# Norms of q and k finished at a step of their own, scatters gathered at three places of a batch, and the second sort beside the first scores

## The diff under test

A step `qn`, 14 ticks ahead of a batch, now finishes the norms of q and k on VectorE; before, the first transpose did, 12 ticks ahead. The rank step (`rk`) and the count (`ct`) come two ticks later. The scatters of the first half, five after each of the eight splits before, stand after the fourth (6), the sixth (6) and the last split (28) of the batches 6 and 7. The second half's sort has to be done by the fifth row block of the last attention instead of the first. `QST` and `KST` (48 KB of a partition) come first among the buffers that `Pb`, `F`, `G1` and `O` (48 KB) lie over, and the gathers of batch 1 and on wait for the last `wo`.

```diff
             at(base - 20 + r, ("qkv", b, r))
         at(base - 17, ("hf", b))
+        at(base - 14, ("qn", b))
         for r, n in enumerate((-12, -10, -7, -4)):
             at(base + n, ("qt", b, 2 * r), ("qt", b, 2 * r + 1), ("kt", b, r))
...
         at(base + 30, ("nd", b))
-        at(base + 33, ("rk", b))
+        at(base + 35, ("rk", b))
         if b % PER == PER - 1:
-            at(base + 35, ("ct", b // PER))
+            at(base + 37, ("ct", b // PER))
...
-    for n in range(-26, len(SPAN) + 17):
+    for n in range(-26, len(SPAN) + 18):
...
+        QST = hb("QST", [P, 2, NH, T], F32R)
+        KST = hb("KST", [P, 2, KV, T], F32R)
         wqkv = hb("wqkv", [P, 2 * D])
...
-        QST = hb("QST", [P, 2, NH, T], F32R)
-        KST = hb("KST", [P, 2, KV, T], F32R)
...
+            sent = 0
             for b in range(NB):
                 pool.wait_ge(qn_ready, HC * (b + 1))
                 for c in range(NC):
                     split(b, c)
                     if b > PER + 1:
-                        n = (b - PER - 2) * 40 + c * 5
-                        for m in range(n, n + 5):
-                            scatter(0, m // TILES, [m % TILES])
-            scatter(0, 2, range(80 - 2 * TILES, TILES))
+                        for _ in range({3: 6, 5: 6, 7: 28}.get(c, 0)):
+                            scatter(0, sent // TILES, [sent % TILES])
+                            sent += 1
+            scatter(0, 2, range(sent - 2 * TILES, TILES))
             for k in range(NT):
                 gather(0, k)
+            full(pool, ("wo", NB - 1, 1))
             for b in range(1, NB):
...
-                elif kind == "qt" and st[2] == 0:
+                elif kind == "qn":
                     finish("hf", st[1])
...
-                    if J == 0 and a == 0:
+                    if J == 4 and a == 0:
                         finish("st", HALVES - 1)
```

More of the change, by code:

```diff
@@ L890, in phase_b @@
                 order.append(("pv", b, r))
-        elif st[0] not in ("nf", "hf", "pre"):
+        elif st[0] not in ("nf", "hf", "qn", "pre"):
             order.append(st)
```

## The computation

```python
h = rmsnorm(x, norm_w)
q, k, v = h @ Wq, h @ Wk, h @ Wv              # 4, 2 and 2 heads of 32
q, k = l2norm(q), l2norm(k)                   # over each head
x = layernorm(x + (x + gate * (softmax(causal(q @ k.T * exp(log_t))) @ v) @ Wo))

def fff(x, node_w, node_b, w1, b1, w2, b2):   # every token goes to one of 16 leaves
    cur = 0
    for _ in range(4):
        cur = 2 * cur + 1 + (x . node_w[cur] + node_b[cur] >= 0)
    leaf = cur - 15
    return relu(x @ w1[leaf] + b1[leaf]) @ w2[leaf] + b2[leaf]

q, k, v = fff(x, *q_tree), fff(x, *k_tree), fff(x, *v_tree)
x = layernorm(x + softmax(q @ k.T / sqrt(128)) @ v)
```

## Baseline

| | before |
|---|---|
| time, median of 3 runs | 2806.76 us (2802.35 to 2807.29) |
| the profiled execution: time, span | 2805.48 us, 2803.6 us |
| granted TensorE clock, mean | 0.949 |
| busy: PE, PEld | 2501.4 us (89%), 1976.8 us (71%) |
| busy: DVE, ACT, POOL | 1894.9 us (68%), 1231.9 us (44%), 518.4 us (18%) |

### Its profile

How to read it: one execution, slowest core, us unless ns; L and a number is a source line. 1 busy time by engine, 2 the same in 40 slices (tenths; PEclk the granted TensorE clock), 3 DMA queues, 4 the chain that set the end, 5 groups by cost and what they waited for, 6 DMA issues and landing times. The chain is left out here.

```text
span 2803.6 us, 59995 instructions
## 1 busy us (share of the span) xinstructions
PE 2501.4 (89%) x21320; PEld 1976.8 (71%) x21320; DVE 1894.9 (68%) x6295; ACT 1231.9 (44%) x2417; POOL 518.4 (18%) x696
## 2 busy tenths in 40 slices
PE   4999999999999999999993698888777987798998
PEld 3888888888888888888882455545445665577776
DVE  5676676767677776776764687777856636554577
ACT  3444544445434454444541354444334543354443
POOL 2000000000000000000000111111064613777351
PEclk9999999999999999999997698999778999899999
DMA  2000000000000000000000000000022564477421
GB/s 93 2 25 25 25 25 1 25 26 25 26 1 25 25 25 8 19 26 25 9 5 27 10 9 1 9 9 9 9 76 74 165 170 124 122 217 215 131 52 32
DMA packets 168143, 135.35 MB, mean 48 GB/s; under 512 B 18785, under 2 KB 157153, under 8 KB 166369
## 3 DMA queue, kind: packets, MB, share of 16 engines
q1 hardware_dynamic: 151600, 105.40, 13.0%
q0 software_dynamic: 12288, 25.19, 3.0%
q10 hardware_dynamic: 4016, 1.38, 0.2%
HBM read 91.80 MB, written 58.98 MB: 54 GB/s over the span
## 5 line engine op out<-in xcount | busy, mean ns | idle before, releaser
L723 PE MATMUL bank<-V,PT 128*128 128x65 f32 x2048 | 255.9, 278 | 0.0
L1167 ACT ACTIVATE b_PTb<-bank,b_scal 128x512 f32<-128x512 f32 x288 | 186.1, 691 | 139.0 <-PE bank L1588 78.6
L723 PEld LDWEIGHTS bank<-V,PT 128*128 128x128 f32 x2048 | 238.2, 191 | 8.8
L1413 DVE TENSOR_REDUCE b_MX<-bank 128x1 f32<-128x512 f32 (+3 forms) x304 | 194.6, 657 | 64.6 <-PE bank L1564 36.7
L350 ACT ACTIVATE AOT<-bank 128x512 f32<-128x512 f32 x128 | 77.2, 603 | 359.6 <-PE bank L740 359.6
L332 ACT ACTIVATE tmp<-bank 128x512 f32<-128x512 f32 x264 | 166.1, 651 | 141.8 <-PE bank L681 141.8
L1103 POOL DMA_INDIRECT b_G<-sorted_out,b_POS x192 | 184.4, 961 | 226.8 <-DMA sorted_out<-b_OB 150.3
L274 POOL TENSOR_TENSOR hlo<-hT,hhi 128x512 fp32r<-128x512 f32 x17 | 27.2, 1598 | 980.6 <-ACTq L323 980.6
L1093 POOL DMA_INDIRECT sorted_in<-b_Y,b_POS x192 | 187.2, 975 | 56.2 <-issue 56.2
L551 DVE TENSOR_TENSOR PT<-bank,mask 128x512 f32<-128x512 f32 x256 | 164.2, 683 | 12.3 <-PE bank L706 12.3
L1198 ACT ACTIVATE b_Pb<-bank,b_nb 128x512 f32<-128x512 f32 x128 | 86.9, 683 | 177.9 <-DVE b_nb L1481 177.9
(11 more groups left out here) (254 smaller groups left out, 5979.1 us busy)
## 6 DMA issues: line engine op xcount, KB each, us to landing
b_WB<-c_leaves SPq DMA_DIRECT2D x288, 97.0 KB
sorted_in<-c_zero SPq DMA_DIRECT2D x96, 192.0 KB, 3.4
b_XB<-sorted_in SPq DMA_DIRECT2D x72, 256.0 KB, 3.5
sorted_out<-b_OB SPq DMA_DIRECT2D x72, 256.0 KB
xl<-L_attn_x SPq DMA_DIRECT2D x17, 256.0 KB, 2.9
x_mid<-xo SPq DMA_DIRECT2D x17, 256.0 KB, 2.0
b_X<-x_mid SPq DMA_DIRECT2D x8, 512.0 KB, 4.0
out<-b_O SPq DMA_DIRECT2D x16, 256.0 KB, 2.7
```

The source lines that it names most:

```text
L723: ins = pe.matmul(ps[h][:, j * W:(j + 1) * W], PT[:, (2 * p + h) % 4, j, :], V[:, s % 2, 8 * half + 2 * j + h, :], start=False, stop=True, ...
L1167: freed(st, act.activation(PTb[:, n % NPT, :], full(act, st)[:, :], ACT.Exp, scale=scal[:, 2:3]))
L1413: freed(st, dve.tensor_reduce(mine[:, part, h:h + heads], ps, AX.X, ALU.max))
```

## A guess before measuring

TensorE sets the pace in the second layer's attention, waiting above all for GpSimd's split of q and k. Scatters 25, norms 25, rank 10 and clock 5 us sum to 65, shaded to 55: 2752 us, between 2712 and 2788.

## Measured

New time over old: 0.976, so faster.

The kernel after takes 2736.93 us (median of 3 runs, 2735.37 to 2742.27) against 2806.76 us before. The ratio is 0.976, with a 95% interval of 0.9735 to 0.9786: 70 us are gone.

A forecast was written before the change was run, and what follows sets the result against it.

The forecast's parts named there:

- the clock's term: Second layer's attention: matmuls behind shortened waits run a little faster; only 5 us counted, since VectorE is then the next limit.
- The scatters: Last two batches of the second layer's attention: scatters removed between the first four splits, some 25 of 40 us waiting goes.
- The norms two ticks earlier: Second layer's attention: norms finished before the transposes halve each first wait, 3.5 us in seven batches, 25 us.
- The rank two ticks later: Second layer's attention: the moved rank step loses most of its 19.3 us of waiting, about 10 us after overlap.
- 10 us taken off for overlap: Whole change: the 65 us sum of the terms was shaded to 55 us for overlap.
- Nothing from the woven sort: Second sort under first scores: removes an 11.97 us wait but gains nothing, as GpSimd's gathers and scatters make TensorE wait longer.
- The way to the other side: Forced norms hold VectorE up, 5 us more in eight batches, no gain from scatters, ending at 2847 us; slower given 0.04.

## Looking back

### Why the prediction was right, and which terms were off

The forecast was 2752 us, between 2712 and 2788, and the measured time is 2736.93 us. The largest single cause of the gain is the move of the scatters: with it alone the kernel took 2772.21 us for 2802.96, 31 us less, and with the scatters alone put back into the new kernel it took 2770.56 us for 2736.93, 34 us more. The norms' step alone gave 16 us and the later rank alone 16 us. The ratios of the three single changes are 0.9888, 0.9942 and 0.993; their product is 0.976, the ratio of the whole. The woven sort (the second half's sort beside the first scores) has no share that these runs can tell from nothing. The new places of the buffers and the wait of the later gathers were not run alone; the product leaves nothing for them.

The mechanism was right, and the size of the clock's term was wrong. The forecast had 60 us of waits, shaded to 50, and 5 us of faster matmuls. From the first split of the second layer's attention to the gathers of the last tree the profiled executions show 45.1 us less idle time of TensorE and 18.2 us less for the same matmuls. That the sum came out near is in part luck: the waits gave less than forecast and the clock three times more.

- **The scatters, forecast at 25 us of waits: right in mechanism, a little too large as a wait.** The forecast said that five scatters between two splits on GpSimd hold up the transposes of q in the last two batches. The trace shows it: a split of 1.4 us came every 7.85 us, since GpSimd works its list in order. With the scatters alone moved, TensorE's waits on the split fell by 21.1 us (67.9 to 46.8). The forecast put the 40 us of waits outside the batches from 1600 to 1960 us mostly with the last two batches, but 8.1 of them lay before 1600 us, where no scatters stand. The rest of the 31 us is the clock.
- **The clock, counted once at 5 us: the term that was mis-sized.** With the scatters alone moved, the same 594 matmuls between the first splits of batches 6 and 7 took 10.4 us less (79.85 to 69.42), at a granted clock of 0.93 for 0.79, beside a wait that fell by 14.0 us. The forecast looked behind the first waits of the batches without scatters, and there it was right: in the whole change the matmuls between the first splits of batches 1 and 6 took only 2.8 us less (340.1 to 337.3). The other 15.4 us came in the last two batches and up to the gathers. The forecast also took VectorE for the next limit, but between those splits of batches 6 and 7 VectorE is busy for 64.7 of 82.1 us and did not stop TensorE from running faster. The Trainium skill's page "TensorE: Matmul & The Clock Gate" (Part 1) says that a hardware block sets the clock by how busy the engine has been recently. The trace agrees: after waits of 7.03 and 6.75 us the product with V took 1.08 us, and 0.64 us some 6 us later.
- **The norms two ticks earlier, forecast at 3.5 us a batch, 25 us: right in kind, too large.** A first wait fell from 7.04 to 4.50 us, and the step alone gave 16 us. The forecast took half of the wait without a row for it. The trace of the kernel before had the number: only a reciprocal, a product and a maximum (1.75, 0.42 and 0.68 us) stood between the pieces of the norms, and only these could go behind, some 2.5 us a batch. Nor were there seven waits to shorten: batch 0's stayed at 7.8 us, and batch 1 had none. Some first waits fell to 3.34 us, but the part beyond 2.5 us is no gain: TensorE came to them later, after two products at the lower clock. The norms still start where the queue lets them, after a layer norm. The waits left over, 18.0 us in the four batches from 1600 to 1960 us where they were 28.3, are theirs.
- **The rank two ticks later, forecast at 10 us after overlap: right for the waits.** It gave 16 us alone. The wait for the routing, 19.7 us, is gone, and 11.5 us of waiting for maxima and the carry came in its place. All together TensorE was idle for 10.1 us less, and its matmuls took 5.0 us less, which the forecast did not count here.
- **10 us taken off for overlap: right for the waits, wrong for the sum.** The single changes took 21.6, 20.6 and 10.1 us of TensorE's idle time, 52.3 together, and the whole change 45.1, so 7 us do overlap. The matmuls went the other way: 9.7 us less, 2.7 more and 5.0 less, 12.0 less together, and 18.2 less in the whole. So the single gains in time, 31, 16 and 16 us, still add up: with the three changes together and the sort first, on the same chip, the kernel took 2741.58 us for 2802.96, 61 us less.
- **Nothing from the woven sort: borne out.** TensorE's wait of 12 us is gone, but the wait for the first scattered blocks of the second half is longer by nearly 4 us, some of the rest lies in other waits between (3.5 us for the last tree's gathers), and the blocks come at 2370.56 us where they come at 2370.30 with the sort first. GpSimd's chain, from the last tree's store through gathers and scatters, sets that point: it issues them one behind the other from 2285.44 us on. With the sort put first again the kernel took 2741.58 us, 4.7 us more by the medians of two sets of runs, but its profiled execution was 1.0 us shorter.
- **The way to the other side did not happen.** VectorE held up by the norms would show in TensorE's waits for row maxima, and those grew by 7 us with the rank moved alone and only from 10.1 to 11.4 us with the norms' step alone.

### What to carry to other kernels

An engine that both computes and issues indirect DMAs does them in its list's order, so put the DMAs behind the last piece of work that another engine waits for soon, and not evenly between the pieces. When a wait of TensorE is taken away, count the matmuls behind it as well: read their time at the granted clock of the stretch and at the clock of an undisturbed one. Before forecasting that an earlier `finish` shortens a wait, list what stands between the pieces of the work it finishes: here no more than that moved. And where a wait fell by more, look at the matmuls ahead of it: if they took longer, the wait only began later.

### What the runs showed of the hardware that was not expected

The clock cost about three quarters of what the waits did that lowered it: between the first splits of batches 6 and 7, with waits of 7.03, 6.75, 3.74 and 3.81 us, the granted clock was 0.79; with the scatters moved, and only the first of these waits left, it was 0.93, and the matmuls gave back 10.4 us beside 14.0 us of waiting. A reciprocal of 128 x 256 out of a bank took VectorE 1.75 us where the product of the same size took 0.42 us, so it is worth a look where a reciprocal stands in VectorE's order. An indirect DMA of one tile of 128 rows kept GpSimd busy for about 0.96 us, and some 1.25 us (gathers) to 1.28 us (scatters) passed from one to the next.
